# A state-space recurrence: B's diagonals built through DRAM, and the product with C taken one unit at a time on GpSimd

### Which function is being tuned?

```python
def _L1_attn_ref(resid, norm_w, W_skip, W_in, conv_w, conv_b, W_d1, W_d2, b_d2, W_Bm, W_Cm, A_log, W_D, W_out):
    ...                                     # x: 512 channels after norm, W_in, convolution, silu
    A = -jnp.exp(A_log)                     # (512, 16)
    delta = jax.nn.softplus(x @ W_d1.T @ W_d2.T + b_d2)
    Bt = x @ W_Bm.T                         # (4, 256, 16)
    Ct = x @ W_Cm.T
    def step(h, inp):
        x_t, d_t, b_t, c_t = inp
        h = jnp.exp(d_t[:, :, None] * A) * h + (d_t * x_t)[:, :, None] * b_t[:, None, :]
        y = jnp.einsum('ben,bn->be', h, c_t)
        return (h, y)
    ...                                     # scan over the 256 steps
    y = y + x * W_D
    y = y * jax.nn.silu(skip)
    return resid + y @ W_out.T
```

### What does the change do?

- In the first stage, attention, SyncE fills a DRAM scratch (4 batches, 2 row groups, 64 rows of 4100 floats, 8.4 MB) with zeros from one row of zeros.
- In `scan_inputs` SyncE stores B of two batches at a time into the scratch in runs of four floats. A row is written at a pitch of 4100 floats and later read at a pitch of 4096, which puts the values on the diagonal. It waits until the first two batches have landed and issues the eight loads (2 MB) of the first batch's diagonals; the second half's store of C and four more stores of B follow.
- In `scan` SyncE loads the diagonals of the other batches; GpSimd's comb product is gone. The matmuls of a batch's first slot wait for the loads instead.
- GpSimd multiplies by C one unit at a time (128x1024 instead of 128x2048), and TensorE's sums run four units behind its inputs instead of five.
- The diagonals' tile and B's and C's rows now live through both stages; the split weights of `scan_inputs` lie in the half of the diagonals' tile that is loaded last.

```diff
@@ -396,6 +397,7 @@
             load_x(2)
             load_x(3)
             load_weights(eng, {name: w[name] for name in w if name not in first + ("wv",)}, dram)
+            diag.zero(eng, dram["zeros"])
 
         @block.gpsimd
         def _(eng):
...
@@ -1217,14 +1219,15 @@
         sq, ss, ms, rms = (sb(f"m_{n}", [P, NT]) for n in ("rstd_sq", "mean_sq", "mean_sq_eps", "rms"))
         XR = sb("m_xr", [P, B, TT, D])
         x = SplitX(nm, sb, "m")
-        w_high, w_low = ({name: sb(f"{name}_{n}", [P, KD, EI], F32R) for name in ("m_in", "m_skip")} for n in ("high", "low"))
+        room = keep.M[:, 1, :, :, :].rearrange("p q k f -> p (q k f)").rearrange("p (a b k e) -> p a b k e", a=2, b=2, k=KD)
+        w_high, w_low = ({name: room[:, a, n, :, :] for n, name in enumerate(("m_in", "m_skip"))} for a in range(2))
         w_high_ready, w_low_ready = nm.sems.new("m_w_high"), nm.sems.new("m_w_low")
         cin = sb("m_conv_in", [P, 2, 2, S + KC - 1])
         cv = sb("m_conv", [P, 2, 2, S])
         d1 = sb("m_d1T", [P, HALF])
         az, lz = sb("m_abs_z", [P, HALF]), sb("m_ln_z", [P, 2, HALF])
         ez = lambda e: XR[:, e, :, :].rearrange("p h f -> p (h f)")
-        bc = sb("m_bcT", [2 * NS, T])
+        bc = keep.bc
         b_parts = sb("m_b_parts", [NS, 2 * NBLK, 2, TB], F32R)
         small = w["m_small"][0]
         norm_w, conv_b, b_d2 = small[:, 0:KD], small[:, KD:KD + KE], small[:, KD + KE:KD + 2 * KE]
...
@@ -1257,11 +1260,18 @@
             for i in range(2):
                 bc_r.now(eng, i, 0)
                 at = slice(i * HALF, (i + 1) * HALF)
-                eng.dma_start(keep.c_dram[:, at], bc[NS:2 * NS, at]).then_inc(bc_out, 16)
-                eng.wait_ge(bc_out, 16 * (i + 1))
+                eng.dma_start(keep.c_dram[:, at], bc[NS:2 * NS, at]).then_inc(keep.bc_out, 16)
                 if i == 0:
+                    eng.wait_ge(keep.bc_out, 16)
                     for m in range(2):
                         keep.load_c(eng, m)
+                    eng.wait_ge(keep.diag.zeroed, 16 * 2 * B)
+                bt_r.now(eng, i, 1)
+                for b in range(2 * i, 2 * i + 2):
+                    keep.diag.write(eng, b, keep.bT)
+                if i == 0:
+                    eng.wait_ge(keep.diag.written, 16 * 4)
+                    keep.load_m(eng, 0)
 
         @block.gpsimd
         def _(eng):
@@ -1442,10 +1452,37 @@
                     delta(i, e)
 
 
+class Diagonals:
+
+
+    def __init__(self, nc):
+        self.dram = nc.dram_tensor("diag_scratch", (B, 2, TB * (ROW + NS // NQ)), F32, kind="Internal").ap()
+        self.zeroed = nc.alloc_semaphore("m_diag_zeroed")
+        self.written = nc.alloc_semaphore("m_diag_written")
+
+    def region(self, b, g):
+        return self.dram[b:b + 1, g:g + 1, :].rearrange("a c f -> (a c f)")
+
+    def zero(self, eng, zeros):
+        for b in range(B):
+            for g in range(2):
+                eng.dma_start(self.region(b, g).rearrange("(t f) -> t f", t=TB),
+                              zeros.to_broadcast((TB, ROW + NS // NQ))).then_inc(self.zeroed, 16)
+
+    def write(self, eng, b, bT):
+
+        n = NS // NQ
+        for g in range(2):
+            places = self.region(b, g).rearrange("(t f) -> t f", t=TB)[:, 0:ROW].rearrange("t (c s) -> t c s", c=NQ * NBLK)
+            eng.dma_start(places[:, :, 0:n], bT[g * TB:(g + 1) * TB, b, :, :, :].rearrange("p q k n -> p (q k) n"))\
+               .then_inc(self.written, 16)
+
+
 class Keep:
 
 
-    def __init__(self, ctx, nc, w):
+    def __init__(self, ctx, nc, w, diag):
+        self.diag = diag
         sb, _ = buffers(ctx, nc)
         self.x2, self.gate = sb("m_x2T", [P, KE, T]), sb("m_gateT", [P, KE, T])
         self.delta = sb("m_deltaT", [P, KE, T])
@@ -1457,6 +1494,10 @@
         self.C = [rows[:, 0, :, :, :], rows[:, 1, :, :, :], third]
         self.bT = sb("m_bT", [P, B, NQ, NBLK, n])
         self.c_in = [nc.alloc_semaphore(f"m_c_in{i}") for i in range(3)]
+        self.M = sb("m_b_diag", [P, 2, NQ, NBLK, TB * n], F32R)
+        self.m_in = [[nc.alloc_semaphore(f"m_diag_in{i}_{q}") for q in range(NQ)] for i in range(2)]
+        self.bc = sb("m_bcT", [2 * NS, T])
+        self.bc_out = nc.alloc_semaphore("m_bc_out")
         self.c_dram = nc.dram_tensor("c_scratch", (NS, T), F32, kind="Internal").ap()
 
     def load_c(self, eng, m):
@@ -1465,6 +1506,15 @@
         eng.dma_start(self.C[m % 3], rows[None, :, :, :].to_broadcast((P, 2, n, S))).then_inc(self.c_in[m % 3], 16)
 
 
+    def load_m(self, eng, b):
+
+        for q in range(NQ):
+            for g in range(2):
+                rows = self.diag.region(b, g)[0:TB * ROW].rearrange("(t f) -> t f", f=ROW)[:, q * ROW // NQ:(q + 1) * ROW // NQ]
+                eng.dma_start(self.M[g * TB:(g + 1) * TB, b % 2, q, :, :].rearrange("p k f -> p (k f)").bitcast(F32), rows)\
+                   .then_inc(self.m_in[b % 2][q], 16)
+
+
 def scan(nc, nm, w, dram, keep):
 
 
@@ -1478,12 +1528,11 @@
         sb, ps = buffers(ctx, nc)
         NN = NS // NQ
         UNITS, SLOTS, PAIRS = B * KE * NQ, B * KE, B * KE * NQ // 2
-        NB, ND, LAG, AHEAD = 6, 3, 5, 3
+        NB, ND, LAG, AHEAD = 6, 3, 4, 3
         dec = sb("m_decay", [P, ND, NN, S])
         hb = sb("m_h", [P, NB, NN, S])
-        M = sb("m_b_diag", [P, 2, NQ, NBLK, TB * NN], F32R)
+        M = keep.M
         ST = sb("m_dxT", [P, KE, NBLK, 2, P], F32R)
-        comb = sb("m_comb", [P, TB])
         room = nm.XN[:, :, :, :].rearrange("p b h f -> p (b h f)")
         dx = room[:, 0:2 * S].rearrange("p (r t) -> p r t", r=2)
         twice = room[:, 2 * S:6 * S].rearrange("p (r k g t) -> p r k g t", r=2, k=NBLK, g=2)
@@ -1495,9 +1544,9 @@
         Y, O = ([bank[:, n * S:(n + 1) * S] for bank in YA] for n in range(2))
         LAST_O = [U[0][:, n * 2 * S:n * 2 * S + S] for n in range(TT)]
         sem = lambda n: nm.sems.new(n)
-        dec_r, u_r, h_r, p_r, y_r, m_r = (sem(f"m_{n}_r") for n in ("decay", "u", "h", "p", "y", "diag"))
+        dec_r, u_r, h_r, p_r, y_r = (sem(f"m_{n}_r") for n in ("decay", "u", "h", "p", "y"))
         dx_r, twice_r, high_r, low_r, tp_r = (sem(f"m_{n}") for n in ("dx_r", "dx_twice", "dxT_high", "dxT_low", "dxT_ps_r"))
-        yT_r, o_r, x_r, comb_in = (sem(f"m_{n}") for n in ("yT_r", "o_r", "x_r", "comb_in"))
+        yT_r, o_r, x_r = (sem(f"m_{n}") for n in ("yT_r", "o_r", "x_r"))
         part_r, whole_r, swapped = (sem(f"m_{n}") for n in ("y_part_r", "y_whole_r", "y_swap_r"))
         block = ctx.enter_context(nc.Block())
 
@@ -1507,11 +1556,16 @@
 
         @block.sync
         def _(eng):
-            eng.dma_start(comb[:, :], dram["comb"]).then_inc(comb_in, 16)
             keep.load_c(eng, 2)
+            keep.load_m(eng, 1)
+            eng.wait_ge(keep.bc_out, 32)
+            eng.wait_ge(keep.diag.written, 16 * 2 * B)
             for m in range(3, 2 * B):
                 b, half = (m - 3) // 2, (m - 3) % 2
-                eng.wait_ge(p_r, (b * KE + KE - 1) * 2 + half + 1)
+                if half and b + 2 < B:
+                    eng.wait_ge(u_r, (b + 1) * KE * NQ)
+                    keep.load_m(eng, b + 2)
+                eng.wait_ge(p_r, (b * KE + KE - 1) * NQ + 2 * half + 2)
                 keep.load_c(eng, m)
 
         @block.scalar
@@ -1582,35 +1636,23 @@
                     eng.wait_ge(twice_r, p - 1)
                 eng.tensor_tensor(dx[:, p % 2, :], keep.delta[:, e, at_b], keep.x2[:, e, at_b], ALU.mult).then_inc(dx_r, 1)
 
-            def diagonals(b, half):
-
-                if b >= 2:
-                    eng.wait_ge(u_r, (b - 2) * KE * NQ + (KE - 1) * NQ + 2 * half + 2)
-                n = 2 * NBLK
-                values = keep.bT[:, b, 2 * half:2 * half + 2, :, :].rearrange("p q k n -> p (q k) n")
-                eng.tensor_tensor(M[:, b % 2, 2 * half:2 * half + 2, :, :].rearrange("p q k (t n) -> p (q k) t n", n=NN),
-                                  values[:, :, None, :].to_broadcast((P, n, TB, NN)),
-                                  comb[:, None, :, None].to_broadcast((P, n, TB, NN)), ALU.mult).then_inc(m_r, 1)
-
             product(0)
             product(1)
-            eng.wait_ge(comb_in, 16)
-            diagonals(0, 0)
             product(2)
-            diagonals(0, 1)
             product(3)
-            for j in range(PAIRS):
-                b, e, q = at(2 * j)
-                m = 2 * b + q // 2
-                eng.wait_ge(h_r, 2 * j + 2)
-                if e == 0:
+            for k in range(UNITS):
+                b, e, q = at(k)
+                m, j = 2 * b + q // 2, k // 2
+                eng.wait_ge(h_r, k + 1)
+                if e == 0 and q % 2 == 0:
                     eng.wait_ge(keep.c_in[m % 3], 16 * (m // 3) + 16)
-                at_h = slice(2 * j % NB, 2 * j % NB + 2)
-                eng.tensor_tensor(hb[:, at_h, :, :], hb[:, at_h, :, :], keep.C[m % 3], ALU.mult).then_inc(p_r, 1)
```

(31 more changed lines are left out.)

### Where does the old version spend its time?

How to read it: one execution, slowest core, us unless ns; L and a number is a source line. 1 busy time by engine, 2 the same in 40 slices (tenths; PEclk the granted TensorE clock), 3 DMA queues, 4 the chain that set the end, 5 groups by cost and what they waited for, 6 DMA issues and landing times. The chain is left out here.

```text
span 852.6 us, 14789 instructions
## 1 busy us (share of the span) xinstructions
PE 730.3 (86%) x5232; PEld 583.9 (68%) x5232; DVE 529.9 (62%) x1049; ACT 426.1 (50%) x874; POOL 358.5 (42%) x208
## 2 busy tenths in 40 slices
PE   5889997644999487748999989976899999999997
PEld 4677775543789464236677767755788888888886
DVE  5755563766578587359799989937633444434443
ACT  3444543774354366778576777423633333433331
POOL 2610030211053402059999999841134433333333
PEclk9999999676899889969899999999899999999999
DMA  9200000000000001310040301001043434343411
GB/s 338 96 1 2 2 2 1 1 1 1 0 1 1 1 0 24 77 52 1 19 82 2 100 1 51 2 0 33 31 129 107 114 102 125 90 129 94 121 43 49
DMA packets 20754, 43.18 MB, mean 51 GB/s; under 512 B 2331, under 2 KB 11803, under 8 KB 20060
## 3 DMA queue, kind: packets, MB, share of 16 engines
q1 hardware_dynamic: 20700, 42.47, 17.0%
HBM read 41.21 MB, written 1.25 MB: 50 GB/s over the span
## 5 line engine op out<-in xcount | busy, mean ns | idle before, releaser
L1644 DVE TENSOR_TENSOR_SCAN m_h<-m_decay,m_u 128x256 f32<-128x256 f32 x256 | 152.2, 665 | 11.7 <-PE m_u L1693 6.2
L1980 POOL TENSOR_TENSOR e_act<-e_gated,e_share_rows 128x512 f32<-128x512 f32 x48 | 78.8, 1642 | 121.8 <-DVE e_gated L2149 121.8
L1541 ACT ACTIVATE m_decay<-m_deltaT,m_A 128x256 f32<-128x256 f32 x256 | 107.8, 497 | 12.9 <-DVE m_h L1644 12.6
L1609 POOL TENSOR_TENSOR m_h<-m_h,m_C 128x2048 f32<-128x2048 f32 x24 | 109.4, 4579 | 8.9 <-DVE m_h L1644 8.9
L2149 DVE TENSOR_TENSOR e_gated<-e_silu,e_up 128x512 f32<-128x512 f32 x56 | 38.5, 688 | 108.0 <-ACT e_silu L2114 80.8
L1693 PE MATMUL m_u<-m_b_diag,m_dxT 128*128 128x256 f32 x512 | 82.2, 306 | 3.9 <-DVE m_h L1644 3.9
L2114 ACT ACTIVATE e_silu<-e_gate 128x512 f32<-128x512 f32 x56 | 33.6, 600 | 101.8 <-PE e_gate L251 101.8
L1693 PEld LDWEIGHTS m_u<-m_b_diag,m_dxT 128*128 128x128 f32 x512 | 69.4, 198 | 16.5 <-issue 8.5
L1718 PE MATMUL m_y<-m_h,identity 64*64 64x256 f32 x512 | 70.2, 395 | 9.9 <-POOL m_h L1609 9.9
L1718 PE MATMUL m_y_crossed<-m_h,identity 64*64 64x256 f32 x512 | 70.2, 395 | 0.0
L251 PE MATMUL e_out<-e_weights_high,e_act_high 128*128 128x256 f32 x224 | 63.3, 283 | 0.8 <-DVE e_act_low L2185 0.8
(11 more groups left out here) (351 smaller groups left out, 1984.5 us busy)
## 6 DMA issues: line engine op xcount, KB each, us to landing
e_weights<-in_experts SPq DMA_DIRECT2D x28, 384.0 KB, 4.3
m_C<-c_scratch SPq DMA_DIRECT2D x6, 1024.0 KB, 9.3
e_share_rows<-share_scratch SPq DMA_DIRECT2D x16, 384.0 KB, 4.0
e_share_rows<-share_scratch SPq DMA_DIRECT2D x16, 256.0 KB, 3.9
m_wide<-c_scratch SPq DMA_DIRECT2D x2, 1024.0 KB, 8.4
e_share_rows<-share_scratch SPq DMA_DIRECT2D x16, 128.0 KB, 3.2
X<-in_x SPq DMA_DIRECT2D x4, 256.0 KB, 5.3
fsT<-in_fsT SPq DMA_DIRECT2D x1, 1024.0 KB, 7.7
```

The costliest lines, as they stand in the source:

```text
L1541: a = eng.activation(dec[:, k % ND, n, :], keep.delta[:, e, b * S:(b + 1) * S], ACT.Exp, scale=keep.A[:, s:s + 1])
L1609: eng.tensor_tensor(hb[:, at_h, :, :], hb[:, at_h, :, :], keep.C[m % 3], ALU.mult).then_inc(p_r, 1)
L1644: h = eng.tensor_tensor_scan(hb[:, k % NB, n, :], dec[:, k % ND, n, :], inputs[:, n, :], 0.0, ALU.mult, ALU.add)
L1980: eng.tensor_tensor(AC[:, h, :], GU[:, h, :], rows, ALU.mult).then_inc(ac_r.sem, 1)
```

### What were the times without the change?

| what | before |
|---|---|
| device time, median of 3 runs | 855.97 us (854.84 to 856.39) |
| the profiled execution, its own time | 854.82 us |
| its span in the profile | 852.6 us |
| busy over the span: TensorE / VectorE / ScalarE / GpSimd | 730.3 / 529.9 / 426.1 / 358.5 us |
| first and last scan of the recurrence begin | 377.3 and 554.9 us |
| 1 MB load of C (1 KB runs), issue to landing | 9.3 us, median of 6 |
| DMA traffic over the span | 43.18 MB |

### Did it help?

Run time went down by 1.1%.

| what | before | after |
|---|---|---|
| device time, median | 856.18 us | 846.25 us (844.56 to 849.37) |
| ratio after / before, 95% interval | | 0.9887 (0.9862 to 0.9913) |
| profiled execution, its own time | 854.82 us | 844.56 us |
| its span | 852.6 us | 842.4 us |
| GpSimd busy over the span | 358.5 us | 335.4 us |

What follows compares the result with a forecast made beforehand. The prediction took GpSimd as the recurrence's fullest engine, with TensorE close behind. Loop -5, tail -3 and entry +3 summed to -5, so 851 us, 8 times in 10 between 844.5 and 860.

Steps and rivals of the forecast that it cites:

- this mechanism: Recurrence: GpSimd is the fullest engine, 40.00 of 40 us; the change takes six in-loop diagonals, 21.8 us, off it.
- The loop: forecast -5: Recurrence's loop: the next limit allows 4.4 to 8 us over roughly 140 us in which GpSimd is full; taken as -5.
- the next limit: Mid-loop: TensorE leaves 1.26 us in 40, VectorE 2.30; without diagonals, from 540 to 555, TensorE is busy 15.00 of 15.
- GpSimd's 10 us per slot: Loop: without diagonals GpSimd needs about 10 us per four-unit slot, below VectorE's four scans of 0.665 us per unit.
- The tail: forecast -3: Recurrence's end: last product shrinks from 4.51 us to about 2.3, one unit's sums instead of two follow; -3 us.
- The entry: forecast +3: Scan stage's start: SyncE must first store 16-byte runs, see them land, issue eight loads and four stores; +3, possibly +1 to +10.
- The 4,096 runs of 16 bytes: Entry, strongest way to be slower: stores take over 20 us, stage opens 12 us later, loop gives 4 back: about 862 us.
- these four stores: Entry: SyncE issues four more stores of B before the scan stage starts for all engines together; no size of their own.
- The prediction's other step: Start of the recurrence: the two opening diagonals hide behind the turning of the inputs, so nothing is gained there.
- the fill fall where DMA is idle: Early in the kernel: the zero fill, 8.4 MB, falls where DMA is idle; no term in the sum.

### Why was the prediction right, and which terms were off?

**The main cause.** GpSimd was the limit of the recurrence's loop, and its diagonals, eight products of 3.6 us of which six lay inside the loop, were what it could lose. With them off GpSimd and the product with C and the sums as before, the time from the first scan to the end of the last fell from 178.28 to 167.83 us. With them left on GpSimd and only the product with C cut into single units (and the sums four behind), it was 179.53 us. The whole change gave 169.15, and the kernel went from 856.18 to 846.25 us. The prediction named this mechanism and the direction, and its range of 844.5 to 860 held the time, but its sum was -5 us where -9.9 was measured. Its terms were further off than the sum: the loop gave 4.1 us more than forecast, the entry took 2.0 more, and 2.7 lie outside the recurrence, so in part the errors cancelled, and that the range held is partly luck.

**The loop: forecast -5, measured -9.1.** This term was mis-sized. The prediction took TensorE for the next limit, because it left only 1.26 us of 40 in one window (440 to 480), and put the same share on the 140 us in which GpSimd is full (4.4 us; it took 5). That window does not stand for the loop. These rows of before (length, busy PE, PEld, DVE, ACT, POOL, clock, DMA) take in more of it:

```profile
398.00:526.00 128.00, 120.22 (x1188) 86.64 (x1190) 117.05 (x205) 88.60 (x211) 128.00 (x39) 0.97 0.18 42
398.00:438.00 40.00, 36.22 (x351) 25.59 (x354) 35.12 (x62) 26.86 (x65) 40.00 (x13) 0.91 0.29 54
438.00:526.00 88.00, 84.00 (x845) 61.05 (x840) 81.93 (x144) 61.73 (x147) 88.00 (x27) 1.00 0.14 37
```

The same stretches after:

```profile
398.00:526.00 128.00, 127.22 (x1278) 92.13 (x1270) 124.70 (x221) 96.78 (x227) 120.81 (x60) 1.00 0.33 75
398.00:438.00 40.00, 39.54 (x410) 28.30 (x403) 40.00 (x72) 32.03 (x76) 40.00 (x21) 1.00 0.45 107
438.00:526.00 88.00, 87.68 (x870) 63.83 (x868) 84.70 (x150) 64.75 (x152) 80.81 (x40) 1.00 0.28 61
```

Before, GpSimd was full over all 128 us, and TensorE had 7.8 and VectorE 11.0 us to spare. Nearly half of this lay in the first 40 us: there TensorE did 410 matmuls after the change instead of 351 and VectorE 72 instructions instead of 62, and VectorE then never idled. In the other 88 us, where TensorE had 4.0 us to spare, it did 870 instead of 845 matmuls, 3% more, and was busy for all but 0.3 us; there the prediction's reading of TensorE as the next limit fits. The granted clock is a rival for the first 40 us, 0.91 before and 1.00 after. But GpSimd was busy for all 40 us at the lower clock too, and with the diagonals left on GpSimd and single units TensorE did only 365 matmuls there at 0.96. So GpSimd set the pace. Over the whole loop the gain is 5%: its first and last slots were not held by GpSimd, which before the change was busy for only 12.81 of the 15 us from 540 to 555.

The prediction also set GpSimd's 10 us per slot (four units) against VectorE's sixteen scans of 0.665 us, 10.6 us. The scans overlap: 256 of them keep VectorE busy for 152.2 us, 9.5 per slot. With its other instructions VectorE took 10.2 us for a slot in which it never idled (after the change, from 398.2 to 428.8 us, three slots), so the order that the prediction gave holds, by less.

**The tail: forecast -3, measured -3.0.** From the end of the last scan to the last addition it took 11.71 us before and 8.69 after; with the pairs and the sums five behind put back 11.72, with the diagonals left on GpSimd but single units and the sums four behind 8.69. The last product took 4.51 us before and 2.35 after, which is 2.2 of the 3.0 us; the sums of one unit instead of two behind it are the rest. The same finer product was not free in the loop: a unit costs 2.38 us against 4.58 for a pair, and the loop grew by 1.25 us with the diagonals on GpSimd and by 1.32 us with them in DRAM. Four units and one product delta·x take GpSimd 10.25 us per slot (4 x 2.38 + 0.73), about what VectorE needs, and from 398 to 438 it is full again after the change; with pairs it was busy for 38.88 of these 40 us. That this is the reason for the 1.32 us is likely and was not shown.

**The entry: forecast +3, measured +5.0.** The price was there, but not where the doubt lay. The 4,096 runs of 16 bytes, feared at over 20 us, had all landed 8.2 us after the first was issued, in time for the loads to follow. What held the engines is SyncE's list: all enter the scan stage together, and after ScalarE had turned B for the second half of the batches, SyncE still had to issue that half's four stores, 5.05 us in which the others waited. The prediction had these four stores in its list and no price of its own for their issue. With them moved behind the entry, the first scan started 12.16 us after the turning, as before the change, instead of 17.12; and in the kernel with pairs, where issuing them took 4.38 us, the stage opened 5.39 us after the turning instead of 6.08. The prediction's other step, that the two opening diagonals gave nothing to gain, was right: from the entry to the first scan it is 11.04 us before and after. The Trainium skill ("DMA: Bandwidth & Descriptors", Specifications) gives 512 bytes as the least transfer for full rate; the trace agrees as far as it goes, with 64 KB in 8.2 us, their issuing included, against 9.3 us for 1 MB in 1 KB runs.

**What the sum left out.** The recurrence as a whole gained 7.19 us (4.96 lost, 12.15 won), and 9.9 were measured. The two profiled executions differ by 10.2 us in their span: 7.2 in the recurrence, 0.7 lost behind it, and 3.8 gained ahead of it: the row that negates A at the start of the inputs' stage begins at 307.62 before and at 303.86 after.

```profile
307.62 0.19 DVE L1410 TENSOR_SCALAR m_A<-m_A 128x64 f32<-128x64 f32 x1
```

```profile
303.86 0.19 DVE L1420 TENSOR_SCALAR m_A<-m_A 128x64 f32<-128x64 f32 x1
```

The change does little there but the fill with zeros. The prediction had the fill fall where DMA is idle; it begins at 17.0 us, and before the change DMA was busy there for 0.74 of the time until 30 us and for 0.01 from 30 to 60. The other kernels do not tie it to that: with the fill this row begins at 303.86, 307.77 and 309.37, without it at 307.62 and 303.97. It goes with the granted clock: from 150 to 300 us its mean was 0.81 where the row begins at 307.62 and 307.77, and 0.83 at 303.86 and 303.97; where it begins at 309.37, the first 150 us had 0.95 instead of 0.98 to 0.99. That the 2.7 us between 7.2 and 9.9 are this scatter is likely and was not shown.

### What carries over to other kernels?

Where several engines are near full, look for the one that is full over the whole loop, and size what the others can give back over that same loop, stretch by stretch: here one window of 40 us left TensorE 1.26 us, and the 128 us around it 7.8. Work that leaves a full engine pays up to the reserve of the next one. Finer pieces pay at the end of the loop, where the last piece is waited for (3.0 us here), and cost inside it (1.3 us). If the program lets all engines enter a stage together, the queue that issues transfers is one of them: its list of stores and waits stands in the way like a computation (5.0 us here), and what the next stage's start does not need belongs behind it.

### What did the runs show of the hardware that was not expected?

- The stores in runs of 16 bytes were quicker than feared: four of them, 4,096 runs, landed within 8.2 us of the first issue (7.3 us in the kernel with the later stores). Issuing was dear: 4.2 and 5.1 us for four, where the issue of 1 MB of C took 0.36 to 0.58 us. Three of each four took 0.62 to 0.68 us, and the third in order 2.01 and 2.96; why is open.
- GpSimd's product costs a little more in halves: 2.38 us for 128x1024 against 4.58 for 128x2048, both fp32, 0.18 us more for a pair. As an estimate from these two, 0.18 us per product and 2.15 ns per column give 0.73 us for its product of 128x256, which took 0.73 (median of sixteen after the change).
- 8.4 MB of zeros written from 17 us on delayed nothing that these traces can tell from the scatter ahead of the recurrence.
